# Two-layer graph network over 8192 nodes: adjacency chunks in up to five places instead of two, and a new order inside a slot

## The diff under test

Chunks get up to five places. Places 0 and 1 are the halves of `adj_in`; 2 and 3 are the memory of `tables` for groups 2 and 3, until these are written; 4 is the memory of the last group of `edges`, once x, which lies there at first, has been split. `HOME` says where a chunk goes: chunks 0 to 27 rotate over places 0 to 3, chunks 28 to 53 over 0, 1 and 4, chunks 54 to 63 over 0 and 1. `LAST` is the chunk that had the place before, whose pack a load waits for; `ASK` the slot in which GpSimd issues the load, `GUEST` the last chunk in a borrowed place. Both halves of a chunk now count on one semaphore. In a slot VectorE packs its chunk right after the batch's masks, ahead of the second half of a tail's sum, both halves of the edge masks, the statistics and the row sums; the low parts of the tables stay ahead of it. The split of a piece of x moves a slot later on VectorE and, for the low part, on ScalarE; ScalarE makes the high part at the end of its slot instead of at its start.

```diff
--- before.py
+++ after.py
@@ -89,6 +89,15 @@
 
 PRIOR = [max([p for p in range(q) if SEGS[p][0] == SEGS[q][0]], default=None) for q in range(NQ)]
 ADDS = [q for q in range(NQ) if PRIOR[q] is not None]
+
+
+HOME = [k % 4 if k < 28 else (0, 1, 4)[(k - 28) % 3] if k < 54 else k % 2 for k in range(K)]
+
+LAST = [max([p for p in range(k) if HOME[p] == HOME[k]], default=None) for k in range(K)]
+FILL = [HOME[:k + 1].count(HOME[k]) for k in range(K)]
+
+ASK = [max(-1 if p is None else p for p in LAST[:k + 1]) for k in range(K)]
+GUEST = {n: max(k for k in range(K) if HOME[k] == n) for n in (2, 3, 4)}
 AFTER = 8
 AGAIN = (K, K + 1, K + 2)
 NSLOT = SLOTS[-1] + 1
@@ -221,9 +230,13 @@
         y_high, y_low = ps[:, 4, :], ps[:, 5, :]
         y_high_t, y_low_t = [y.rearrange("p (t c) -> p t c", t=GT) for y in (y_high, y_low)]
 
+        homes = [in_raw[:, 0:8192], in_raw[:, 8192:16384],
+                 tab_raw[:, 2 * 4 * JC * D:3 * 4 * JC * D].bitcast(U8),
+                 tab_raw[:, 3 * 4 * JC * D:4 * 4 * JC * D].bitcast(U8),
+                 E_raw[:, (NS - 1) * JB * P:]]
+
         def half(k, h):
-            n = 4096 * (2 * (k % 2) + h)
-            return in_raw[:, n:n + 4096]
+            return homes[HOME[k]][:, 4096 * h:4096 * (h + 1)]
 
         def bits_of(S, c):
             n = (S * JB + c * JC) * P
@@ -235,9 +248,9 @@
 
         s_x, s_w, s_ident, s_const, s_spread, s_less = sems(
             "x_in", "weights_in", "identities", "constants", "spread", "W_less_ready")
-        s_setup, s_setc, s_c12 = sems("setup_products", "setup_copied", "c12_ready")
+        s_setup, s_setc = sems("setup_products", "setup_copied")
         s_vh, s_vr, s_vl = sems("x_high", "x_rest", "x_low")
-        s_adj = [[sem(f"adj_in_{n}_{h}") for h in range(2)] for n in range(2)]
+        s_adj = [sem(f"adj_in_{n}") for n in range(5)]
         s_seen, s_p1, s_p2, s_pk, s_conv, s_turn, s_evac, s_u0, s_l0 = sems(
             "seen", "packed_4", "packed_2", "packed_1", "packed_converted", "packed_turned", "edges_ready",
             "edge_masks_ready", "layer0_multiplied")
@@ -328,7 +341,7 @@
             for v in range(1, NCH):
                 e.wait_ge(s_x, 16 * v)
                 if v > 1:
-                    e.wait_ge(s_adj[(v - 2) % 2][1], 16 * ((v - 2) // 2 + 1))
+                    e.wait_ge(s_adj[HOME[v - 2]], 32 * FILL[v - 2])
                 x_piece(v)
             xg_load(0)
 
@@ -452,19 +465,25 @@
         def _(e):
             def load(k, h):
                 S, c = divmod(k, NCH)
-                if k >= 2:
-                    if h:
-                        e.wait_ge(s_p1, k - 1)
-                    else:
-                        e.wait_ge(s_pk, k - 1)
+                if LAST[k] is None:
+                    if HOME[k] == 4:
+                        e.wait_ge(s_vl, NCH)
+                elif h:
+                    e.wait_ge(s_p1, LAST[k] + 1)
+                else:
+                    e.wait_ge(s_pk, LAST[k] + 1)
                 r = S * SR + h * GR
                 e.dma_start(half(k, h).bitcast(F8C).rearrange("p (b c) -> p b c", b=GT),
                             adj[r:r + GR, c * CC:(c + 1) * CC].rearrange("(b p) c -> p b c", p=P))\
-                    .then_inc(s_adj[k % 2][h], 16)
-
-            for k in range(2):
-                for h in range(2):
-                    load(k, h)
+                    .then_inc(s_adj[HOME[k]], 16)
+
+            def loads(k):
+                for n in range(K):
+                    if ASK[n] == k:
+                        for h in range(2):
+                            load(n, h)
+
+            loads(-1)
             e.memset(idf, 0.0).then_inc(s_ident, 1)
             e.memset(idb[:, :], 0.0).then_inc(s_ident, 1)
             e.wait_ge(s_ident, 2)
@@ -493,9 +512,7 @@
                 for n, slot in enumerate(AGAIN):
                     if k == slot:
                         table_products_again(n)
-                for h in range(2):
-                    if 2 <= k + 2 < K:
-                        load(k + 2, h)
+                loads(k)
                 for S, off in tails(k):
                     if off == 3:
                         ones_column(S)
@@ -532,8 +549,7 @@
                 e.tensor_tensor(x_in[:, sl, :], x_in[:, sl, :], v_hl[:, 0, sl, :], ALU.subtract).then_inc(s_vr, 1)
 
             def check_and_pack(k):
-                for h in range(2):
-                    e.wait_ge(s_adj[k % 2][h], 16 * (k // 2 + 1))
+                e.wait_ge(s_adj[HOME[k]], 32 * FILL[k])
                 a8, b8 = half(k, 0), half(k, 1)
                 a, bb = a8.bitcast(U32), b8.bitcast(U32)
                 w = CC // 4
@@ -624,7 +640,7 @@
                 e.reduce_sum(e1c[:, sl], yT8, AX).then_inc(s_e1c, 1)
                 e.wait_ge(s_pe, 2 * S + 2)
                 e.reduce_sum(t2[:, sl], xg[:, :, :], AX).then_inc(s_er, 1)
-                e.wait_ge(s_c12, 1)
+                e.wait_ge(s_setc, 2)
                 e.wait_ge(s_e1c, 2 * S + 1)
                 e.tensor_scalar(e1c[:, sl], e1c[:, sl], c_sum[:, :], None, ALU.add).then_inc(s_e1c, 1)
                 e.wait_ge(s_er, S + 1)
@@ -747,7 +763,7 @@
                 e.tensor_copy(u12[:, :], ps[:, 4, 0:2])
                 e.tensor_tensor(c12[:, :], ps[:, 4, 2:4], biases[:, 2 * D:2 * D + 2], ALU.add).then_inc(s_setc, 1)
                 e.wait_ge(s_setc, 1)
-                e.tensor_tensor(c_sum[:, :], c12[:, 0:1], c12[:, 1:2], ALU.add).then_inc(s_c12, 1)
+                e.tensor_tensor(c_sum[:, :], c12[:, 0:1], c12[:, 1:2], ALU.add).then_inc(s_setc, 1)
 
             def h_sum():
                 e.wait_ge(s_hc, 1)
@@ -787,6 +803,16 @@
                     masks(m)
                     after(m)
                 for S, off in tails(k):
+                    if off == 5 and (S < 4 or S == NS - 1):
+                        low(S, yT8, xg[:, :, :])
+                for n, slot in enumerate(AGAIN):
+                    if k == slot + 2:
+                        low(4 + n, xr_b, xr[n])
+                if 1 <= k <= NCH:
+                    split_rest(k - 1)
+                if k < K:
+                    check_and_pack(k)
+                for S, off in tails(k):
                     if off == 2:
                         v_of(S, 1)
                 if 1 <= k <= K:
@@ -796,17 +822,8 @@
                         statistics(S)
                     if off == 3:
                         e_sums(S)
-                    if off == 5 and (S < 4 or S == NS - 1):
-                        low(S, yT8, xg[:, :, :])
-                for n, slot in enumerate(AGAIN):
-                    if k == slot + 2:
-                        low(4 + n, xr_b, xr[n])
-                if k < K:
-                    check_and_pack(k)
                 if 1 <= k <= K:
                     edge_masks(k - 1, 1)
-                if k < NCH:
-                    split_rest(k)
                 if k == 2:
                     weights_spread()
                 if k == 4:
@@ -960,6 +977,8 @@
                 e.wait_ge(s_turn, k + 1)
                 if k >= 4 * NCH:
                     e.wait_ge(s_vl, NCH)
+                if k >= (NS - 1) * NCH:
+                    e.wait_ge(s_pk, GUEST[4] + 1)
                 e.activation(bits_of(k // NCH, k % NCH), psT, ACT.Copy).then_inc(s_evac, 1)
 
             def gates(m):
@@ -1021,6 +1040,8 @@
                         e.wait_ge(s_pt2, 2 * (S - 4) + k // 2 + 1)
                     else:
                         e.wait_ge(s_pt, 2 * min(S, 4) + k // 2 + 1)
+                    if S in GUEST:
+                        e.wait_ge(s_pk, GUEST[S] + 1)
                     e.activation(tab[:, S, k], src, ACT.Copy).then_inc(s_hi, 1)
 
             def a_c(q):
@@ -1056,13 +1077,13 @@
 
             e.wait_ge(s_const, 1)
             for k in range(NSLOT):
-                if k < NCH:
-                    split_high(k)
                 for S, off in tails(k):
                     if off == 3:
                         x1_of(S)
                 if 1 <= k <= K:
                     edges_of(k - 1)
+                if 1 <= k <= NCH:
+                    split_low(k - 1)
                 for S, off in tails(k):
                     if off == 4:
                         e1_turned(S)
@@ -1082,7 +1103,7 @@
                 if k < K:
                     convert(k)
                 if k < NCH:
-                    split_low(k)
+                    split_high(k)
                 for S, off in tails(k):
                     if off == 1:
                         y_of(S)
```

## What the kernel has to compute

```python
def _L0_gnn_ref(V, adj, w1, w2, w3, bias):
    o1 = jnp.matmul((adj == 1).astype(jnp.float32), jnp.matmul(V, w1))
    o2 = jnp.matmul((adj == 2).astype(jnp.float32), jnp.matmul(V, w2))
    o3 = jnp.matmul((adj == 3).astype(jnp.float32), jnp.matmul(V, w3))
    return o1 + o2 + o3 + bias

def _L1_gnn_ref(X, adj, W, b, we1, be1, we2, be2):
    h = X @ W.T + b
    e1 = h @ we1 + be1
    e2 = h @ we2 + be2
    e = e1 + e2.T
    e = jnp.where(e >= 0, e, LEAKY_SLOPE * e)
    scores = jnp.where(adj > 0, e, NEG_INF)
    attention = jax.nn.softmax(scores, axis=1)
    return attention @ h
x = _layernorm(x + _L0_gnn_ref(x, adj, L0_gnn_w1, L0_gnn_w2, L0_gnn_w3, L0_gnn_bias), axis=-1)
x = _layernorm(x + _L1_gnn_ref(x, adj, L1_gnn_W, L1_gnn_b, L1_gnn_we1, L1_gnn_be1, L1_gnn_we2, L1_gnn_be2), axis=-1)
```

## Where the time went without the edit

| | |
|---|---|
| time, median of 3 runs | 1655.66 us (1648.62 to 1657.33) |
| the profiled execution's own time | 1649.26 us |
| its span | 1647.6 us |
| PE busy | 1435.8 us (87%) |
| PEld busy | 666.6 us (40%) |
| DVE busy | 1090.1 us (66%) |
| ACT busy | 982.0 us (60%) |
| POOL busy | 116.1 us (7%) |
| chain that ended last | PE 47%, DVE 19%, ACT 18%, DMA 10%, issue 6% |
| mean granted TensorE clock | 0.973 of full speed |

### Its profile

The page is one execution under the profiler, slowest core; times in us unless marked ns, Lnnn a source line. Parts: engine busy times, 40 slices in busy tenths (PEclk is TensorE's granted clock), DMA queues, the critical chain, the costliest instruction groups (busy, mean ns, idle before and its releaser), DMA issues.

```text
span 1647.6 us, 19425 instructions
## 1 busy us (share of the span) xinstructions
PE 1435.8 (87%) x6934; PEld 666.6 (40%) x6934; DVE 1090.1 (66%) x2432; ACT 982.0 (60%) x1536; POOL 116.1 (7%) x154
## 2 busy tenths in 40 slices
PE   0766686798899999999999996999999998998996
PEld 0323233344344444444444442444444444444443
DVE  3566565777778777768768748476565766666563
ACT  2332613625646655555654658578778788788774
POOL 1110111110101011110111011000000000000000
PEclk9998898999999999999999998999999999999998
DMA  9999888896896887987987511000001000100100
GB/s 121 129 123 94 92 85 87 98 117 72 105 113 74 105 80 75 112 81 80 110 82 90 64 52 52 7 26 26 19 13 47 26 26 26 52 27 26 33 0 14
DMA packets 124164, 109.60 MB, mean 67 GB/s; under 512 B 4960, under 2 KB 115104, under 8 KB 124064
## 3 DMA queue, kind: packets, MB, share of 16 engines
q0 software_dynamic: 67584, 67.12, 45.1%
q1 hardware_dynamic: 56480, 41.20, 8.7%
HBM read 296.49 MB, written 13.14 MB: 188 GB/s over the span
## 4 chain that ended last, share of the span: by engine, by line
PE 47%; DVE 19%; ACT 18%; DMA 10%; issue 6%; SPq 0%; DVEq 0%; ACTq 0%
PE ps L1187 29%; PE ps L1146 14%; ACT neg_masks L972 13%; DMA edges<-x 6%; DVE neg_masks L581 3%; DMA e_row<-e_scratch 3%; DVE pos_masks L583 2%; DVE seen L543 2%; DVE adj_in L540 2%; PE ps L1155 2%; ACT packed_bf L957 2%; DVE edge_masks L562 1%; DMA e_scratch<-e_turned 1%; DVE adj_in L548 1%; DVE tables L644 1%
## 5 line engine op out<-in xcount | busy, mean ns | idle before, releaser
L972 ACT ACTIVATE neg_masks<-e_row,cols 128x512 int8<-128x512 f32 x1024 | 640.4, 708 | 184.1 <-PE ps L1187 138.0
L1187 PE MATMUL ps<-pos_masks,tables 128*128 128x512 fp8e4 x2048 | 616.0, 383 | 66.0 <-DVE pos_masks L583 58.3
L1187 PE MATMUL ps<-neg_masks,tables 128*128 128x512 fp8e4 x2048 | 615.4, 382 | 0.0
L1146 PE MATMUL ps<-edge_masks,tables 128*128 128x512 fp8e4 (+1 forms) x2048 | 468.3, 388 | 0.0
L1187 PEld LDWEIGHTS ps<-pos_masks,tables 128*128 128x128 f16 x2048 | 197.0, 98 | 323.4 <-issue 96.8
L581 DVE TENSOR_TENSOR neg_masks<-pos_masks,neg_masks 128x2048 uint16<-128x2048 uint16 x128 | 158.5, 1238 | 253.4 <-ACT neg_masks L972 252.0
L1187 PEld LDWEIGHTS ps<-neg_masks,tables 128*128 128x128 f16 x2048 | 201.7, 98 | 246.7 <-issue 8.7
L1146 PEld LDWEIGHTS ps<-edge_masks,tables 128*128 128x128 f16 x2048 | 202.7, 100 | 236.4 <-issue 19.3
L957 ACT ACTIVATE packed_bf<-packed 128x1024 bf16<-128x1024 uint8 x64 | 67.5, 1055 | 299.1 <-DVE packed L552 299.1
L562 DVE TENSOR_SCALAR edge_masks<-edges 128x512 uint16<-128x512 uint16 x512 | 114.7, 287 | 160.9 <-PE ps L1146 131.0
L583 DVE TENSOR_TENSOR pos_masks<-pos_masks,neg_masks 128x2048 uint16<-128x2048 uint16 x128 | 156.8, 1225 | 4.4
(11 more groups left out here) (116 smaller groups left out, 599.8 us busy)
## 6 DMA issues: line engine op xcount, KB each, us to landing
adj_in<-adj POOLq DMA_DIRECT2D x128, 512.0 KB, 11.9
e_row<-e_scratch SPq DMA_DIRECT2D x34, 256.0 KB, 4.6
part_scratch<-a_c_rows SPq DMA_DIRECT2D x18, 256.0 KB, 4.6
part_in<-part_scratch SPq DMA_DIRECT2D x18, 256.0 KB, 3.0
edges<-x SPq DMA_DIRECT2D x8, 512.0 KB, 11.8
x_rows<-x SPq DMA_DIRECT2D x8, 512.0 KB, 7.3
x_scratch<-x SPq DMA_DIRECT2D x8, 512.0 KB, 10.7
edge_masks<-x_scratch SPq DMA_DIRECT2D x16, 256.0 KB, 3.3
```

The source lines that it names most:

```text
L972: ins = e.activation(GN[:, n:n + GR].bitcast(I8), e1row[:, q % 2, :], ACT.Sign, bias=t2[:, JC * c + j:JC * c + j + 1])
L1146: ins = e.matmul(ps[:, h, :], v_hl[:, i, JC * c + j, :], U0[:, n:n + GR].bitcast(kind), start=c == 0 and j == 0 and i == 0, stop=c == NCH ...
L1187: ins = e.matmul(z_bank(q, k), tab[:, c, 2 * k + i, j, :], mask[:, n:n + GR].bitcast(F8A), start=first and j == 0 and i == 0, stop=final a ...
```

## Expected

TensorE sets the end, with loads bounding the first 108 us; gains of about 19 us up to chunk 15, 12 in the next stage and 10 after sum to 41 us, giving 1615 us, between 1594 and 1642.

## On the chip

New time over old: 0.973, so faster.

| | before | after |
|---|---|---|
| time, median of 4 runs each | 1652.14 us (1647.75 to 1657.33) | 1609.09 us (1608.20 to 1610.17) |
| ratio | | 0.973, 95% interval 0.970 to 0.976 |
| span of the profiled execution | 1647.6 us | 1606.5 us |
| PE busy | 1435.8 us (87%) | 1435.4 us (89%) |

What follows compares the result with a forecast made beforehand.

Steps and rivals of the forecast that it cites:

- TensorE's idle time before 600 us: TensorE, busy 73.8% at 200 to 300 us and 84.8% at 300 to 400: this early idle time can be taken.
- the pack sat in a ring: Product, mask, pack, conversion, turn: packing first takes the pack out; TensorE waited 36.4 us for the converted chunk, 150 to 300 us.
- the 8 us that the prediction gave as TensorE's need: Plain slots behind tail slots: they can fall from 10.3 us towards the 8 us that TensorE needs.
- the loads stop in a tail's slots and need two more places to run on: Tail slots: with two places the next load waits for the pack; places for two more chunks let loads run on.
- some 34 us of a stage of eight slots come from the tail's slots: Chunks 7 to 15: a stage costs 116 us, eight plain slots 82; some 34 us come from a group's tail slots.
- the first 108 us stay: Start of the kernel: the first 108 us, bound by loads, do not change.
- The predicted 19 us up to chunk 15: Stage up to chunk 15: about 19 us gained, 116 towards 97, above the loads' 80.
- 12 were predicted: The next stage, after chunk 15 and already fuller with batches: 12 us gained.
- 10 were predicted: 300 to 400 us and what follows: 10 us gained of the some 15 us idle there.
- the predicted sum of 41 us: Whole kernel: gains of about 19, 12 and 10 us, together 41 us.
- nothing comes back behind 600 us: Behind 600 us: TensorE is full, so no time is gained there.
- The way in which it could have ended slower: Full slots: packing first delays edge masks and row sums by 4 us, eating 20 us over 40 slots; 1675 us, chance 0.04.

## Looking back

### Why the time fell by 43 us, and why the prediction's reason was half wrong

The kernel works in slots, one for each chunk of the adjacency matrix: VectorE packs the chunk, ScalarE converts it, TensorE turns it, VectorE makes the edge masks of an earlier chunk and TensorE multiplies them. A slot's length is here the time from one turn to the next. A plain slot holds nothing else; a tail's slots also finish a group of rows, and a full slot also holds a batch of the second layer.

The main cause is the order on VectorE. With the pack moved ahead of the edge masks and of a tail's work, and the chunks still in two places, the kernel took 1599.4 us, 54.6 less than the 1654.0 us of before in the same comparison. The extra places cost time: the whole order with two places took 1597.7 us and the whole change 1609.1 us, and with the old order the places made 1668.8 us out of 1653.3 us. So the 43 us are about 55 us from the order, less about 11 us for the places.

- **That TensorE's idle time before 600 us was what could be taken** was right. With the whole change its busy time per 100 us rose from 73.8 to 87.4 (200 to 300 us) and from 84.8 to 95.2 (300 to 400 us); the total stayed at 1435 us. From 700 to 800 us it had 0.6 us to give.
- **That the pack sat in a ring** (product, edge mask, pack, conversion, turn, next product) was right, and leaving the ring brought the whole gain, not a part. A plain slot fell from 10.3 to 7.4 us with two places, below the 8 us that the prediction gave as TensorE's need, and TensorE's wait for the converted chunk in the stretch 150 to 300 us from 36.4 to 6.8 us with the pack first alone. The slots of a tail shortened as well: slots 18, 19 and 20 took 15.2, 17.1 and 12.4 us before, and 14.0, 8.9 and 9.4 us with the pack first alone. No run separated what the pack owes there to standing ahead of the edge masks and what to standing ahead of the tail's sum and statistics.
- **That the loads stop in a tail's slots and need two more places to run on** was the step that failed. It was argued from a pause of some 2.5 us in the loads and from an estimated 10 us a chunk being more than a plain slot of 8 us. But in the kernel before, the pack waited for no load at all between 105 and 1000 us. The pause is there because no pack had freed a place, and the pack was late for the ring's sake; an earlier pack frees the place earlier. With two places and the new order, plain slots ran at 7.3 us, and the pack waited for loads 6.7 us in total over the same stretch: the longer slots around the plain ones (27.0, 14.3, 14.5 us) leave the loads their time. The wait of a load for a pack was read as the lack of a place, when it was a sign of the late pack.
- **That some 34 us of a stage of eight slots come from the tail's slots** was misread. In the kernel before, slots 8 to 15 took 34 us more than eight plain ones, but only some 14 us of that lie in the tail's slots 10 to 12. The other 20 lie in slots 13 and 14 (26.2 and 14.3 us), which hold the first batches of the second layer, and these took 27.0 and 14.3 us with the new order and two places.
- **That the first 108 us stay** was wrong, and this is the price of the places. Chunk 8 was turned at 136.8 us instead of 123.4, because pieces of x came every 16 us and not every 12.5 on average; behind it the 512 KB of x's rows for the first group of x1 took 27.5 us to land (15.8 before, 9.7 with two places and the new order). The predicted 19 us up to chunk 15 came out as 1.2 us; the next eight chunks gave 18 (12 were predicted), and what followed 21.7 (10 were predicted). These add up to the 41.1 us between the two spans: the predicted sum of 41 us was met because the errors cancel, which is luck. With two places and the whole order the same chunks gave 16.3 us up to chunk 15.
- **That nothing comes back behind 600 us** was nearly right: 4.2 us came back between chunks 39 and 63, nearly all in slots of 14.7 to 15.2 us that fell to 14.3.
- **The way in which it could have ended slower**, edge masks delayed in the full slots, didn't come: full slots hold 14.3 us in both orders, some fell there from 15.0 or 15.7, and only slot 34 grew, from 17.4 to 17.7 us, in every kernel with the new order. One slot of the whole change alone was longer, slot 30 with 15.9 us instead of 14.3.

How the places cost time was tested by using the borrowed ones later. From chunk 10 on, the pieces of x came as with two places, but the 256 KB row that the first batches of the second layer need took 17.6 us to land instead of 4.5, slot 13 took 41.6 us instead of 27.0, and the kernel 1608.1 us. From chunk 26 on, the row of slot 25 took 9.3 us instead of 4.5, that slot 24.3 instead of 19.6, against 3.8 us won in slot 29, where the pack waited for no load in either run, so that this gain stays unexplained; the kernel took 1598.6 us. The loads are bulk and can be early without use; pieces of x and rows of the second layer are small and awaited. With two places the queue of the chunk loads has gaps, in which a small transfer has the engines to itself: it moved nothing while the row of slot 13 took its 4.5 us, and its packets took 92.9% of the 16 engines' time while that row took 17.6 us. Meanwhile the queues move no more: between 45 and 105 us they wrote 121 to 125 GB/s after and 125 to 137 before, at a DMA share near 1.1 in both (0.98 in the last stretch of before). The Trainium skill, "DMA: Bandwidth & Descriptors", section "Queues, rings and completion order", says that each DMA engine takes turns between the queues that have work for it, a packet at a time. By that rule a transfer of another queue is slowed as soon as the chunk queue always has work, and the traces agree: the rows' 4.5 us grew to 9.3 and 17.6 us. How the time grows with the number of loads ahead was not measured. The run with the borrowed places from chunk 26 on also speaks against a cost of the memory itself: with them in use, slots 29 and 37 took 19.2 and 15.0 us, against the 23.0 and 14.9 us with two places.

The later split of the pieces of x is worth next to nothing: putting it back changed 1609.1 into 1608.3 us with five places, and 1597.7 into 1599.4 us with two, where before read 1653.3 and 1654.0 us beside them. The intervals of the two ratios overlap.

### What to carry to other kernels

Before adding a buffer, ask why the buffer is freed late: here a load waited for the pack, the pack for an edge mask, and the edge mask for TensorE, and moving the pack ahead was worth 55 us where the extra buffers cost 11. Then ask whether anything waits for what the buffer holds: here, behind the first 105 us, no pack did. In an engine's fixed order, put work whose inputs are already there ahead of work that waits for the engine it feeds. In this kernel, bulk prefetch on queues that were already full was not free; it took bandwidth from small transfers that a chain waited for, and moving the burst only changed which of them it hit.

### What was not expected of the hardware

That loads which nobody waits for yet delay others by so much: a row of 256 KB, asked for right behind 512 KB on its own queue, took 4.5 us to land when the queue of the chunk loads had run empty and 17.6 us right behind a burst of loads into borrowed places, and 512 KB of rows 27.5 us instead of 15.8. The rate of the queues suggests why there is nothing to win: in a plain slot of the kernel before a lone stream of chunk loads moved about 106 GB/s written as bytes, four times that read, since int32 is cast to one byte; that is an estimated 424 GB/s. The Trainium skill, "Perfetto Trace Analysis", section "Roofline", puts the limit of a core's 16 DMA engines at about 435 GB/s. By that figure a stream of chunks alone fills them, and this trace comes within 3% of it.
